# Attention and gated step in one kernel: the prologue reordered between the engines, with unread products on TensorE

## What was changed

In the prologue alone, except for the row of maxima:

- x's second quarter is loaded ahead of the identity, and the first pair's weights ahead of the fourth quarter.
- Each normed tile has its own count, and TensorE turns a tile as soon as it is there. The fourth quarter's norm is made by ScalarE, with a shift that VectorE computes between two maxima.
- The projections of chunks 1 to 3 and of the values use `unit_half`: twice two products on 64 rows each in place of whole ones, the first half behind one maximum and the second behind the next.
- `warm(count, bank)` issues pairs of products whose output nobody reads: 13 before the first turn, 2 behind it, 3 and 8 at the last two maxima of block 0, 10 in the first scores.
- ScalarE's and GpSimd's order follows: chunk 1's queries are staged behind the last two copies of xT, and GpSimd makes the last low parts ahead of the values.
- Scores 0, 1, 2 stand behind early maxima 1, 3, 5 instead of 3, 4, 5.
- A row of maxima goes to both rows of `max_rows` as one transfer, in every block.

```diff
--- before.py
+++ after.py
@@ -45,8 +45,8 @@
     def extra_at(self, q):
 
         p, r = divmod(q, self.rounds)
+        k = p * self.chunks + r // 8 + 1
         if r % 8 == 4:
-            k = p * self.chunks + r // 8 + 1
             return [("turn", k)] if k < self.blocks else []
         if r == 10:
             return [("out", p - 1, 3)] if p > 0 else []
@@ -95,7 +95,7 @@
     NSTAT = 6
 
 
-    halves = [u for u in plan.units[len(plan.first):] if u[0] in ("keys_queries", "value", "out")]
+    halves = [u for u in plan.units[1:] if u[0] in ("keys_queries", "value", "out")]
     halves = {u: i + 1 for i, u in enumerate(halves)}
 
     def full(unit):
@@ -189,7 +189,7 @@
             return 2 - 2 * (i % 2)
 
 
-        XT = (0, 6, 7, 6)
+        XT = (0, 1, 4, 5)
 
         def bank(c, second):
             return ps[:, (0, 4, 6, 2)[c] + second, :]
@@ -208,11 +208,12 @@
             return bank(c, 1) if c < 3 else bank(0, 0)
 
         x_in = [sem(f"x{c}_in") for c in range(4)]
+        x_normed = [sem(f"x{c}_normed") for c in range(4)]
         x_again_in, ident_in_sem, vec_in = sem("x_again_in"), sem("ident_in"), sem("vec_in")
         wp_in, wo_in, ffn_in = sem("wp_in"), sem("wo_in"), sem("ffn_in")
         max_in = sem("max_in")
         first_full, first_free = sem("first_full"), sem("first_free")
-        first_lo, v_biased = sem("first_lo"), sem("v_biased")
+        first_shift, first_lo, v_biased = sem("first_shift"), sem("first_lo"), sem("v_biased")
         xT_full, xnT_ready = sem("xT_full"), sem("xnT_ready")
         half_set, rows_set, values_set, consts_set = sem("half_set"), sem("rows_set"), sem("values_set"), sem("consts_set")
         aux_full, aux_free = sem("aux_full"), sem("aux_free")
@@ -254,10 +255,8 @@
                 sp.wait_ge(aux_free, full(("turn", k)))
                 if k >= 2:
                     sp.wait_ge(scores_ready, 2 * T * (k - 1))
-                for e in range(2):
-                    sp.dma_start(max_rows[k % 2][e * DH:e * DH + 1, :].bitcast(F32)
-                                 .rearrange("a (t q) -> a t q", q=P),
-                                 minus_max[4 * e:4 * e + 4, :].bitcast(F32)).then_inc(max_in, 16)
+                sp.dma_start(max_rows[k % 2][0:P:DH, :].bitcast(F32).rearrange("e (t q) -> e t q", q=P),
+                             minus_max[:, :].bitcast(F32)).then_inc(max_in, 16)
 
             def gather_sums(k):
                 for e in range(2):
@@ -273,12 +272,13 @@
             x_tiles, y_tiles = (a.rearrange("(t p) d -> p t d", p=P) for a in (x, y))
             for c in range(4):
                 sp.dma_start(x_first[:, 4 * c:4 * c + 4, :], x_tiles[:, 4 * c:4 * c + 4, :]).then_inc(x_in[c], 16)
-                if c == 0:
+                if c == 1:
                     sp.dma_start(ident[:, :], ident_in).then_inc(ident_in_sem, 16)
-            sp.dma_start(wp[:, :], w_pair[0]).then_inc(wp_in, 16)
+                if c == 2:
+                    sp.dma_start(wp[:, :], w_pair[0]).then_inc(wp_in, 16)
             sp.dma_start(wo[:, :], w_out[0:P, :]).then_inc(wo_in, 16)
             sp.dma_start(vec[:, :], vecs).then_inc(vec_in, 16)
-            sp.wait_ge(rows_set, 2)
+            sp.wait_ge(rows_set, 3)
             row_in(0)
 
             def weights_in(p):
@@ -361,9 +361,9 @@
                                         ALU.subtract).then_inc(x1_ready, 1)
 
             nc.gpsimd.memset(minus_half[:, :], -0.5).then_inc(half_set, 1)
-            for i in range(2):
-                nc.gpsimd.memset(max_rows[i][:, :].bitcast(F32), 0.0).then_inc(rows_set, 1)
+            nc.gpsimd.memset(max_rows[1][:, :].bitcast(F32), 0.0).then_inc(rows_set, 1)
             nc.gpsimd.memset(ones[:, :].bitcast(F32), 1.0).then_inc(rows_set, 1)
+            nc.gpsimd.memset(max_rows[0][:, :].bitcast(F32), 0.0).then_inc(rows_set, 1)
             set_values(0)
             pool.wait_ge(half_set, 1)
             for c in range(4):
@@ -377,7 +377,7 @@
                     nc.gpsimd.tensor_tensor(staged[0][:, lo, cols], first_full_kq[j][:, cols],
                                             staged[0][:, hi, cols].bitcast(F32), ALU.subtract).then_inc(first_lo, 1)
 
-            for c in range(3):
+            for c in range(4):
                 first_lows(c)
             for j in range(4):
                 pool.wait_ge(aux_free, full(("value", 0, j // 2)) - 1 + j % 2)
@@ -386,7 +386,6 @@
                                         ALU.add).then_inc(v_biased, 1)
             for h in range(2):
                 value_lo(0, h)
-            first_lows(3)
 
             pool.wait_ge(first_lo, 8)
             pool.wait_ge(vec_in, 16)
@@ -429,7 +428,8 @@
 
                     act.wait_ge(scores_ready, 2 * S * (p - 1))
                 for j, (part, at) in enumerate(((KH, BK), (QH, BQ))):
-                    act.wait_ge(aux_full, 2 * u + (j + 1 if p == 0 else 2))
+
+                    act.wait_ge(aux_full, 2 * u + (j + 1 if p == c == 0 else 2))
                     nc.scalar.activation(staged[p % 2][:, part, c * CH:(c + 1) * CH], ps[:, a + j, :], ACT.Identity,
                                          bias=wp[:, at:at + 1]).then_inc(stage_hi, 1)
 
@@ -455,6 +455,13 @@
                     act.wait_ge(pv_done, 2 * S * (p - 1))
                 nc.scalar.copy(values_hi[p % 2][:, :, 8 * h:8 * h + 8, 0:DH], both_heads(h)).then_inc(v_hi, 1)
 
+            def first_hi(c, j):
+                unit = ("keys_queries", 0, c)
+                part, at = ((KH, BK), (QH, BQ))[j]
+                act.wait_ge(aux_full, full(unit))
+                nc.scalar.activation(staged[0][:, part, c * CH:(c + 1) * CH], ps[:, aux(unit) + j, :], ACT.Identity,
+                                     bias=wp[:, at:at + 1]).then_inc(stage_hi, 1)
+
             def turned(c):
                 act.wait_ge(xT_full, c + 1)
                 nc.scalar.copy(xnT[:, c * CH:(c + 1) * CH], ps[:, XT[c], :]).then_inc(xnT_ready, 1)
@@ -471,22 +478,31 @@
             act.wait_ge(wp_in, 16)
             turned(0)
             keys_queries_hi(0, 0)
-            for c in range(1, 4):
-                turned(c)
+            turned(1)
             for j in range(2):
                 first_whole(0, j)
+
+            act.wait_ge(x_in[3], 16)
+            act.wait_ge(first_shift, 1)
+            for t in range(12, 16):
+                nc.scalar.activation(xn_first[:, t, :], x_first[:, t, :], ACT.Identity, scale=rstd[:, t:t + 1],
+                                     bias=minus_shift[:, t:t + 1]).then_inc(x_normed[3], 1)
             for c in range(1, 4):
-                keys_queries_hi(0, c)
+                first_hi(c, 0)
+                if c == 1:
+                    turned(2)
+                    turned(3)
+                first_hi(c, 1)
                 for j in range(2):
                     first_whole(c, j)
             for h in range(2):
                 for j in range(2):
                     u, a = number["value", 0, h], aux(("value", 0, h))
-                    act.wait_ge(aux_full, 2 * u + j + 1)
+                    act.wait_ge(aux_full, 2 * u + 2)
                     nc.scalar.copy(values_full[:, 8 * h + 4 * j:8 * h + 4 * j + 4, :].rearrange("p t d -> p (t d)"),
                                    ps[:, a + j, :]).then_inc(aux_free, 1)
-            for h in range(2):
-                value_hi(0, h)
+            value_hi(0, 0)
+            value_hi(0, 1)
             for g in range(3):
                 exp(g)
                 cast(g)
@@ -609,7 +625,7 @@
             def write_row(k):
                 ve.wait_ge(aux_full, full(("turn", k)))
                 if k > 0:
-                    ve.wait_ge(max_in, 32 * k)
+                    ve.wait_ge(max_in, 16 * k)
                 else:
 
                     ve.wait_ge(aux_free, full(("value", 0, 1)))
@@ -720,25 +736,41 @@
                     nc.vector.tensor_tensor(y_sb[:, tiles, :], y_sb[:, tiles, :], x_sb[:, tiles, :],
                                             ALU.add).then_inc(y_ready, 1)
 
-            for c in range(5):
-                if c < 4:
-                    ve.wait_ge(x_in[c], 16)
-                    moments_of(XLN, c, lambda j: x_first[:, 4 * c + j, :])
-                if c > 0:
-                    normalise(XLN, c - 1, xn_first, lambda j: x_first[:, 4 * (c - 1) + j, :])
+            def first_moments(c):
+                ve.wait_ge(x_in[c], 16)
+                moments_of(XLN, c, lambda j: x_first[:, 4 * c + j, :])
+
+            def first_norm(c):
+                ve.wait_ge(rstd_ready[XLN], c + 1)
+                for t in range(4 * c, 4 * c + 4):
+                    nc.vector.tensor_scalar(xn_first[:, t, :], x_first[:, t, :], moments[:, t, 0:1], rstd[:, t:t + 1],
+                                            ALU.subtract, ALU.mult).then_inc(x_normed[c], 1)
+
+
+            first_moments(0)
+            first_moments(1)
+            first_norm(0)
+            first_moments(2)
+            first_norm(1)
+            first_moments(3)
```

(101 more changed lines are left out.)

## The computation

```python
def attn(x, W_w, W_b, out_w, out_b):
    qkv = x @ W_w.T + W_b                      # x: (1, 2048, 128), W_w: (3072, 128)
    q, k, v = map(split_heads, jnp.split(qkv, 3, axis=-1))
    attn = softmax(einsum('bhik,bhjk->bhij', q, k) * 64 ** -0.5)
    out = einsum('bhij,bhjk->bhik', attn, v)   # heads joined: (1, 2048, 1024)
    return out @ out_w.T + out_b
def ffn(x, ...):                               # one step, c0 = in_c broadcast
    c = sigmoid(x @ wf.T + c0 @ uf.T + bf) * c0 + sigmoid(x @ wi.T + c0 @ ui.T + bi) * tanh(x @ wc.T + c0 @ uc.T + bc)
    return tanh(x @ wo.T + c @ uo.T + bo)
x = x + layernorm(attn(layernorm(x)))
x = x + layernorm(ffn(layernorm(x)))
```

## Baseline

| | before |
|---|---|
| time, median of 3 | 1492.47 us (1492.27 to 1493.52) |
| profiled execution, its own time | 1490.11 us |
| its span in the profile | 1488.1 us |
| PE busy | 1459.4 us (98%) |
| DVE busy | 1377.9 us (93%) |
| ACT busy | 1157.9 us (78%) |
| POOL busy | 195.4 us (13%) |
| chain that ended last | PE 95%, DVE 3%, issue 1%, POOL 1% |

### One profiled run, no edit

How to read it: one execution, slowest core, us unless ns; L and a number is a source line. 1 busy time by engine, 2 the same in 40 slices (tenths; PEclk the granted TensorE clock), 3 DMA queues, 4 the chain that set the end, 5 groups by cost and what they waited for, 6 DMA issues and landing times.

```text
span 1488.1 us, 31208 instructions
## 1 busy us (share of the span) xinstructions
PE 1459.4 (98%) x12693; PEld 1270.7 (85%) x12693; DVE 1377.9 (93%) x1483; ACT 1157.9 (78%) x1185; POOL 195.4 (13%) x143
## 2 busy tenths in 40 slices
PE   6999999999999999999999999999999999999997
PEld 3698998889988899888989899887888889999775
DVE  7899999999999999999999999999999999999877
ACT  4687877877787777878878787787788777887884
POOL 6100110011100010001100011000110001100142
PEclk9899999999999999999999999999999999999999
DMA  1002222112222211222210222211222220132221
GB/s 41 8 2 8 8 16 9 8 5 15 8 9 10 9 12 5 9 10 9 16 7 4 10 9 16 8 7 5 15 9 9 10 8 5 7 60 10 9 9 29
DMA packets 19551, 17.28 MB, mean 12 GB/s; under 512 B 10128, under 2 KB 15760, under 8 KB 19408
## 3 DMA queue, kind: packets, MB, share of 16 engines
q1 hardware_dynamic: 19408, 15.28, 19.7%
HBM read 5.71 MB, written 1.05 MB: 5 GB/s over the span
## 4 chain that ended last, share of the span: by engine, by line
PE 95%; DVE 3%; issue 1%; POOL 1%; ACT 0%; DMA 0%; SPq 0%; DVEq 0%; ACTq 0%
PE ps L813 47%; PE ps L783 32%; PE ps L855 8%; PE ps L920 6%; DVE chunk_max L603 1%; PE ps L946 1%; DVE xn L570 0%; DVE chunk_max L733 0%; DVE stats L559 0%; POOL rstd L327 0%; PE ps L951 0%; DMA x_first<-in_x_dram 0%; ACT probs L440 0%; PE ps L777 0%; POOL var_eps L324 0%
## 5 line engine op out<-in xcount | busy, mean ns | idle before, releaser
L440 ACT ACTIVATE probs<-ps 128x1024 f32<-128x1024 f32 x512 | 525.8, 1027 | 240.9 <-PE ps L783 240.9
L627 DVE TENSOR_TENSOR probs_lo<-probs,probs_hi 128x1024 fp32r<-128x1024 f32 x512 | 647.0, 1264 | 67.4 <-ACT probs_hi L447 56.5
L603 DVE TENSOR_REDUCE chunk_max<-ps 128x2 f32<-128x1024 f32 x496 | 603.2, 1217 | 1.5 <-PE ps L855 1.3
L447 ACT CAST probs_hi<-probs 128x1024 fp32r<-128x1024 f32 x512 | 537.7, 1050 | 16.6 <-ACT probs L440 0.4
L783 PE MATMUL ps<-staged 64*128 64x512 f32 x3072 | 480.2, 403 | 1.9 <-ACT probs L440 1.9
L813 PE MATMUL ps<-probs_hi,values_hi 64*128 64x512 f32 x2040 | 459.0, 404 | 0.6 <-ACT numer L523 0.4
L813 PE MATMUL ps<-probs_hi,values_lo 64*65 64x512 f32 x2040 | 445.5, 390 | 0.0
L813 PE MATMUL ps<-probs_lo,values_hi 64*128 64x512 f32 x2040 | 445.3, 389 | 0.0
L783 PEld LDWEIGHTS ps<-staged 64*128 64x128 f32 x3072 | 323.3, 185 | 46.2 <-ACT probs L440 11.6
L813 PEld LDWEIGHTS ps<-probs_lo,values_hi 64*128 64x128 f32 x2040 | 235.3, 184 | 54.9
L813 PEld LDWEIGHTS ps<-probs_hi,values_hi 64*128 64x128 f32 x2040 | 234.2, 184 | 23.2 <-issue 4.9
(11 more groups left out here) (103 smaller groups left out, 493.0 us busy)
## 6 DMA issues: line engine op xcount, KB each, us to landing
recip<-recip SPq DMA_DIRECT2D x31, 256.0 KB, 11.1
wp<-in_w_pair_dram SPq DMA_DIRECT2D x8, 257.0 KB, 2.7
x_first<-in_x_dram SPq DMA_DIRECT2D x4, 256.0 KB, 4.3
max_rows<-minus_max SPq DMA_DIRECT2D x64, 2.0 KB
out_dram<-xn SPq DMA_DIRECT2D x4, 256.0 KB, 2.3
ffn<-in_w_ffn_dram SPq DMA_DIRECT2D x1, 832.0 KB, 12.9
wo<-in_w_out_dram SPq DMA_DIRECT2D x8, 64.0 KB, 2.0
sums<-numer SPq DMA_DIRECT2D x31, 4.0 KB, 2.0
```

The source lines that it names most:

```text
L440: nc.scalar.activation(probs[:, g % 2, :].rearrange("p (b c) -> p b c", c=CH), ps[:, SC:SC + 2, :], ACT.Exp, scale=SCALE).then_inc(probs_r ...
L447: nc.scalar.copy(probs_hi[:, g % 4, :], probs[:, g % 2, :]).then_inc(hi_ready, 1)
L603: nc.vector.tensor_reduce(chunk_max[:, k % 2, :, t, c], ps[:, a:a + 2, :], AX.X, ALU.max).then_inc(aux_free, 2)
L627: nc.vector.tensor_tensor(probs_lo[:, g % 4, :], probs[:, g % 2, :], probs_hi[:, g % 4, :].bitcast(F32), ALU.subtract).then_inc(lo_ready, 1)
```

## Timing with the edit

Run time went down by 0.58%.

| | before | after |
|---|---|---|
| median | 1492.37 us (4 runs, 1489.78 to 1493.52) | 1483.09 us (4 runs, 1482.15 to 1483.63) |
| profiled execution, its own time | 1490.11 us | 1483.09 us |
| its span | 1488.1 us | 1481.3 us |

The ratio is 0.9942, 95% interval 0.993 to 0.9955: 9.3 us by the medians, 6.7 to 10.4 us by the interval. The two profiled executions are 7.0 us apart.

What follows compares the result with a forecast made beforehand. It took the changed part to be bound by a relay between TensorE and VectorE. Head 2.3, middle 3.3 and tail 2.3 sum to 7.9 us off 1492.5, giving 1484.6 us, range 1481.0 to 1488.0.

Steps and rivals of the forecast that it cites:

- the first step of the prediction: Behind the first use of the probabilities: an unchanged TensorE stream, 98% busy, so prologue savings arrive at the end one for one.
- the head: Start to the first maximum: unread products, tile-by-tile transposes and earlier loading save time, less a VectorE shift; net 2.3 us.
- the middle: First maxima: eleven steps fall from 1.49 us to mostly VectorE's own 1.15 us through half units, saving 3.3 us.
- the tail: Last of the first maxima to first value products, 15.9 us: one transfer, fewer products before scores, kept clock save about 2.3 us.
- unread products ahead of the first real ones: In the head: the first two projections, 3.51 us, should give back about 1.3 us.
- the order of the loads and the turns by tile: In the head: transposing tile by tile and loading x's second quarter before the identity, about 1.3 us saved by estimate.
- the shift for ScalarE's norm: In the head: the little shift operation on VectorE takes 0.3 us back.
- the earlier first exponential: Before the first value products: two products instead of four ahead of the first scores, part of about 2.3 us.
- the one transfer: At the row of maxima: one transfer instead of two, part of about 2.3 us, not priced alone.
- the kept clock: Between the first maxima and first value products: a clock that stays up, part of about 2.3 us.
- the strongest way to the other side: 25 unread pairs ahead of real work run at about 0.8 us each, 20 us; kernel about 1495 us; chance of slower 0.03.

## Afterwards

### Why the prediction held, and which of its terms did not

**The outcome.** The prediction was 1484.6 us, 7.9 us faster; measured were 1483.1 us, 9.3 us faster by the medians (6.7 to 10.4 us by the interval) and 7.0 us between the two profiled executions. The main cause is that VectorE starts on its sixteen first maxima 3.1 us earlier (12.12 instead of 15.23 us) and then is no longer held up by TensorE: they take 19.41 us instead of 22.05. Together these bring the value products forward by 5.75 of the 6.2 us that the trace shows there, and behind them runs a TensorE stream that the change leaves alone but for the row of maxima, one transfer in place of two. That everything saved in the prologue arrives at the end was the first step of the prediction, and it held within about 1 us: from the first value products to the end of the span it is 1434.9 us before and 1434.3 us after. Over the profiled executions of all eight kernels here the same stretch, taken from TensorE's timeline, is between 1434.9 and 1435.9 us, so differences of less than 1 us between their times say nothing of the prologue.

That 7.9 us lies between the 7.0 and the 9.3 measured is partly luck. On the traces the head gave 0.8 us more than forecast, the middle 0.7 less and the tail 1.8 less, which makes 6.2; the medians add 2.3 us that no term of the forecast had.

**The head: predicted 2.3 us, measured 3.1.** That unread products ahead of the first real ones would give back what the first two projections pay was right: 3.51 us before, 1.95 us after, and 3.60 us again with all unread products left out. That kernel took 1486.4 us, 3.3 us more than the kernel after, and its first value products started 1.85 us later; with only the late ones left out they started 0.04 us later, so the early 15 pairs are worth 1.8 us (2.7 by the medians of these two kernels). Even without them the first product for a maximum started at 13.46 instead of 14.59, which is 1.1 us for the order of the loads and the turns by tile; I had estimated 1.3. The granted clock in the profile stands at 1.00 for the whole head in every kernel here and so does not show the difference; the durations do. The Trainium skill, page "TensorE: Matmul & The Clock Gate", section "What's actually happening", says that the throttled state is the default and activity releases it. By that rule, a first burst of throwaway work makes the real work behind it quick, and the trace agrees in the durations: 1.95 against 3.60 us. Where the granted clock is seen to move, in the wait for the row, it stands at 0.50 from 35 to 40 us in the kernel without late unread products, which is 1.2 of 2.4 GHz, and at 1.00 in the kernel after; ahead of the fall TensorE had waited 1.98 us for VectorE's last maxima.

**The middle: predicted 3.3 us, measured 2.6.** The mechanism was right: in the kernel before a maximum's product and a whole projection take 0.43 + 1.06 = 1.49 us, VectorE alone goes at 1.15. But nine steps go at that pace there (the maxima from 18.06 to 31.52 us), not the eleven I had counted: 3.1 us, with another 0.5 in the two steps ahead of them. With halves, 14 maxima run without a pause. With the projections whole again in the new order, the 1.49 us steps come back and the kernel takes 1486.0 us; with the halves alone put into the old kernel it takes 1488.65 instead of 1491.6 us, and its sixteen maxima take 19.4 instead of 22.05 us. So the halves alone give the 2.65 us. Of the 3.6 us the new order gives 1.0 back, because it puts something between the first maxima: the shift for ScalarE's norm (0.61 us, for which I had taken off only 0.3, in the head) makes the second maximum start 1.68 us after the first, and the units and turns ahead of the third make it 1.65 us, where 1.15 would do. In the Trainium skill, page "TensorE: Matmul & The Clock Gate", section "The mechanism" of Part 3, products on different row groups of the array run concurrently. The trace agrees: in the steady rounds a pair of 64-row products spans 0.39 us, as long as one of them is recorded, and adds 0.23 us to the chain.

**The tail: predicted 2.3 us, measured 0.5. This is the step that failed.** I had counted the earlier first exponential, the one transfer and the kept clock as time saved, with no row that showed the first value products waiting for any of them. The exponential did come nearer to the last of the first maxima: 4.8 us behind it (36.35 less 31.53) instead of 6.6 (43.85 less 37.28). But what the first value products wait for is VectorE, which has eight more maxima and two low parts to do before the bank that TensorE needs is free: ten operations of 1.15 us, 11.5 of the 14.3 us from 31.53 to 45.80. In the kernel before it had the same ten there, and they ended 14.8 us behind the sixteenth maximum (52.04 less 37.28). The new order gives VectorE only two maxima for the wait where the old one gave four, so it pauses 1.56 us there, and it is busy without a pause from 36.65 on:

```profile
32.73 2.36 DVE L619 TENSOR_REDUCE chunk_max<-ps 128x2 f32<-128x1024 f32 x2 [0.19 <-PE ps L898]
36.65 2.36 DVE L619 TENSOR_REDUCE chunk_max<-ps 128x2 f32<-128x1024 f32 x2 [1.56 <-PE ps L898]
38.92 1.22 DVE L643 TENSOR_TENSOR probs_lo<-probs,probs_hi 128x1024 fp32r<-128x1024 f32 x1
```

That is VectorE's timeline of the kernel after. The three things that the tail was to gain from gave little or nothing:

- The kept clock. In the kernel before the granted clock stands at 0.50 from 35 to 40 us, 0.59 to 45 and 0.75 to 50; in the kernel after it is 1.00 throughout. With the 21 late unread pairs left out it fell to 0.50 again and the value products came only 0.04 us later (0.6 us by the medians, 1483.65 against 1483.09).
- The earlier row. In the kernel before TensorE never waits for it: the pair that needs it, at 43.16 us, follows the scores at once. In the kernel without the late pairs it does wait, 0.54 us: the row lands 1.75 us after its transfer is issued (32.80 to 34.55). In the kernel after it would have been there at about 34.4 us by this, and the ten pairs hold the pair that needs it until 35.90.
- The earlier exponential. Without the late pairs it starts 0.94 us earlier still, and VectorE goes on at 35.91 instead of 36.65. But its first low part then overlaps a copy on GpSimd (37.21 to 39.10 us) and takes 2.00 us instead of 1.22. With all unread pairs left out the same happened (1.98 us, beside the copy from 39.02 to 40.90). So that the late pairs cost nothing is in part a coincidence: without this overlap the kernel without them would have reached its value products up to 0.7 us earlier, by my estimate from these rows. No run moved the copy.

**The order of the first scores.** Putting them at their old places, without the late unread pairs, took 1485.3 us and started the value products 0.8 us later, so the interleaving is worth that, or up to 1.5 us but for the slow low part. With the ten pairs kept at the old places they cost much more: they took 4.04 us instead of 2.43 (the granted clock is 0.66 from 35 to 40 us) and VectorE stood idle 3.47 us behind them; 1486.15 us, value products 2.6 us later. That is the small form of what I had named as the strongest way to the other side (unread products at the slow pace in front of real work), and it needed just another place in the same program. Its price was too high: I had put down 0.8 us for a pair, and even there a pair took 0.40. In the change as it stands it does not happen.

**The sum.** On the traces the head's early pairs give 1.8 us, the rest of the head 1.1, the halves 2.0 (new order) to 2.65 (old order), the order of the scores 0.8: 5.7 to 6.4 us, against 6.2 seen. The one transfer in place of two was not run by itself. The medians differ by 2.3 us more than the two profiled executions, because the kernel before was profiled in a quick one. What its slower executions lose is not in a trace here, but it goes with their mean granted clock: of 23 later executions of the kernel before, the eight at 0.991 took 1491.6 to 1493.3 us, and the eleven at 0.993 or 0.994 took 1490.3 to 1491.6 but for one of 1492.4; the four at 0.992 lie on both sides. The kernel after stood at 0.997 to 0.999. One place was seen: in the old order with halves, in the slowest of ten executions, eight turns that need 1.04 us took 1.92 and the granted clock stood at 0.50 from 35 to 50 us. That stretch took 1.1 us longer than in the kernel before. It is a candidate only.

### What to carry to other kernels

Where two engines hand work to each other, count the work of each between two fixed points before pricing a wait that one of them loses: the first exponential came 1.8 us nearer and brought 0.5 us, because VectorE had 11.5 us of work there in either order. Unread products are worth placing ahead of the first real matmul, where nothing else can run; inside the program each pair is in-order time, and ten pairs that cost 2.4 us at the full clock cost 4.0 us when they came behind a pause. When an engine is let go earlier, look at what it then runs beside: 0.7 us won for VectorE went into an operation that overlapped GpSimd's copy. Two products on 64 rows each, in different halves of the array, made the same projection quick enough to hide behind the reduction beside it.

### What the runs showed of the hardware

- The granted clock reads 1.00 in the head although the first projections take 3.60 us there without earlier work and 1.95 us with it. In the first microseconds the durations tell, not the clock column.
- TensorE's early pace is not the same from execution to execution: eight turns behind the same work took 1.04 us in one and 1.92 us in another. The kernel before ranged over 3.7 us in four runs, the kernel after over 1.5 us. The Trainium skill, page "TensorE: Matmul & The Clock Gate", section "What's actually happening", says that the point of the change varies from run to run with where the first matmul lands; the two durations fit that.
- A clock at half its level for 5 us cost 0.04 us (46.46 against 46.42 us for the value products) where VectorE was the bound. In the old order of the scores with halves, a stay of 15 us there went with 16.50 us for the same part of the program, against 15.37 where the clock came back sooner.
- VectorE's first subtraction of two 128x1024 tensors takes 1.22 us and took 2.00 and 1.98 us in the two executions in which it started inside GpSimd's copy of 128x2048 elements; it ended 1.1 us behind the copy both times.
